# The drain of a 24-layer pipeline and the first stage behind it: fixed per-engine orders and a sigmoid from an exponential

**Profiler page.** The page is one execution under the profiler, slowest core; times in us unless marked ns, Lnnn a source line. Parts: engine busy times, 40 slices in busy tenths (PEclk is TensorE's granted clock), DMA queues, the critical chain, the costliest instruction groups (busy, mean ns, idle before and its releaser), DMA issues.

```text
span 1352.3 us, 45061 instructions
## 1 busy us (share of the span) xinstructions
PE 1248.5 (92%) x18014; PEld 894.3 (66%) x18014; DVE 973.5 (72%) x2472; ACT 930.2 (69%) x2301; POOL 745.0 (55%) x753
## 2 busy tenths in 40 slices
PE   6999978999999999999999999999978789999887
PEld 5777734666777677667776777677766667775543
DVE  3666647888888888888888888888864545654766
ACT  5777745677777777777777777777766566653981
POOL 3444437888878888878778877877751033000000
PEclk9999988999999999999999999999999889999998
DMA  4000032222224322432243224322310200000000
GB/s 201 1 2 1 1 106 65 69 65 58 64 61 124 79 62 66 123 75 61 61 125 80 62 61 123 79 63 61 89 36 1 107 1 17 6 0 1 1 1 16
DMA packets 68319, 76.95 MB, mean 57 GB/s; under 512 B 14864, under 2 KB 62992, under 8 KB 67600
## 3 DMA queue, kind: packets, MB, share of 16 engines
q1 hardware_dynamic: 68112, 74.07, 20.5%
HBM read 26.31 MB, written 0.52 MB: 20 GB/s over the span
## 4 chain that ended last, share of the span: by engine, by line
PE 44%; ACT 21%; DVE 20%; issue 10%; POOL 3%; DMA 0%; SPq 0%; DVEq 0%; ACTq 0%; POOLq 0%
ACT slot L1991 4%; PE banks L778 3%; PE banks L763 3%; PE banks L392 2%; DVE arena L1203 2%; DVE arena L1204 2%; DVE small L1212 2%; PE banks L421 2%; DVE small L1213 2%; PE banks L406 2%; DVE arena L1205 2%; DVE arena L1225 2%; PE banks L697 2%; PE banks L686 2%; PE banks L677 2%
## 5 line engine op out<-in xcount | busy, mean ns | idle before, releaser
L1417 POOL TENSOR_TENSOR arena<-arena,small 128x512 f32<-128x512 f32 x96 | 100.1, 1042 | 152.8 <-DVE small L1227 152.8
L997 ACT ACTIVATE arena<-banks 128x512 f32<-128x512 f32 x96 | 57.4, 598 | 143.5 <-PE banks L714 143.2
L1203 DVE TENSOR_TENSOR arena<-banks,rotary 128x512 f32<-128x512 f32 x192 | 131.7, 686 | 32.5 <-ACT arena L967 18.4
L1392 POOL TENSOR_TENSOR arena<-arena 128x512 f32<-128x512 f32 x96 | 122.5, 1276 | 36.3 <-DVE arena L1205 36.2
L763 PE MATMUL banks<-arena 64*64 64x32 f32 x6144 | 112.3, 220 | 16.9 <-issue 8.4
L1397 POOL TENSOR_TENSOR arena<-arena 128x512 f32<-128x512 f32 x96 | 122.6, 1277 | 1.7 <-DVE arena L1205 1.7
L763 PEld LDWEIGHTS banks<-arena 64*64 64x64 f32 x6144 | 100.2, 134 | 29.0 <-ACT arena L1019 13.0
L564 POOL TENSOR_TENSOR arena<-arena,small 128x512 f32<-128x512 f32 x64 | 66.5, 1039 | 88.3 <-DVE small L498 88.3
L677 PE MATMUL banks<-slot,z 128*128 128x512 f32 x192 | 101.9, 613 | 6.5 <-DVE z L1342 3.4
L778 PE MATMUL banks<-arena,slot 128*128 128x128 f32 x768 | 104.1, 279 | 1.3 <-ACT arena L1027 1.2
L1404 POOL TENSOR_TENSOR arena<-arena,small 128x512 f32<-128x512 f32 x96 | 100.5, 1047 | 1.7 <-ACT small L1007 1.7
(11 more groups left out here) (333 smaller groups left out, 3324.9 us busy)
## 6 DMA issues: line engine op xcount, KB each, us to landing
arena<-arena SPq DMA_DIRECT2D x576, 64.0 KB, 2.0
slot<-in_pack_dram SPq DMA_DIRECT2D x28, 339.5 KB
arena<-arena SPq DMA_DIRECT2D x288, 32.0 KB, 1.9
slot<-in_pack_dram SPq DMA_DIRECT2D x2, 2713.5 KB
slot<-in_pack_dram SPq DMA_DIRECT2D x1, 3525.5 KB
slot<-in_pack_dram SPq DMA_DIRECT2D x1, 2316.5 KB
slot<-in_pack_dram SPq DMA_DIRECT2D x4, 337.0 KB
slot<-in_pack_dram SPq DMA_DIRECT2D x7, 158.0 KB
```

What stands on the lines that cost most here:

```text
L1203: e.tensor_tensor(rot, made, cos, ALU.mult)
L1392: e.tensor_tensor(m.rot_q[u % ROTS], m.rot_q[u % ROTS], m.sin_q[u % 2], ALU.add).then_inc(s["q_added"], 1)
```

**Timings so far.**

| what | value |
|---|---|
| time, median of 3 runs | 1362.94 us (1359.32 to 1362.99) |
| the profiled execution | 1354.34 us, its span 1352.3 us |
| PE busy | 1248.5 us (92% of the span) |
| DVE busy | 973.5 us (72%) |
| ACT busy | 930.2 us (69%) |
| POOL busy | 745.0 us (55%) |

**Computes.**

```python
x = x + tanh(g_xattn[0]) * L0_xattn(layernorm(x), ctx)
x = x + tanh(g_ffn[0])   * L0_ffn(layernorm(x))          # six layers: local attention, then a gated FFN
x = x + tanh(g_xattn[1]) * L1_xattn(layernorm(x), ctx)
x = x + tanh(g_ffn[1])   * L1_ffn(layernorm(x))          # begins with logits = x @ proj, then entmax15
...                                                      # two more pairs

def L1_xattn(char_emb, subword_emb):
    char2sub = softmax(Q_char @ K_sub.T * scale) @ V_sub      # head 0
    sub2char = softmax(Q_sub @ K_char.T * scale) @ V_char     # head 1
    gate = sigmoid(concat([char2sub, sub2char]) @ Wg.T + bg)
    return gate * char2sub + (1 - gate) * sub2char
```

**Patch.** The slots behind the last unit are gone (`LOCAL_SLOTS = UNITS`). In their place each engine gets one program, `pe_drain`, `act_drain`, `dve_drain`, `pool_drain`, in which every remaining step of the local layers, the whole second cross attention of all batches, the mix, and the layer norms and logits of the next part are written out one after the other, with the waits each needs and with the PSUM bank as an argument. All eight banks are used by any step, and each batch has head, value, result and layer norm buffers of its own. The mathematics of the steps stays, but for the mix: the gate came from `tanh` (half of it plus a half), and now comes from `exp(-z)`, a sum with 1 and a reciprocal. The six idle matmuls in the wait for the last batch's mix go, and so do the two activation table loads around the `tanh`; those around the GELU stay. Cut to its core:

```diff
-LOCAL_SLOTS = UNITS + RENEW - 3
+LOCAL_SLOTS = UNITS
...
-L1_BANKS = ((QB, KB, TB), (QB, KB, TB), (VB, PB, S0), (QB, KB, TB))
-MIX_BANKS = (FB, S1, S0, TB)
...
-def pe_l1_turn(e, s, m, b, k):
-    into, p = l1_banks(m, b)[0 if k else 2], m.l1_heads[b][k][2]
-    e.wait_ge(s["at_normalised"], 2 * b + k + 1)
-    if k == 0 and b == 0:
-        e.wait_ge(s["k_kept"], UNITS)
-    if k == 0 and b == 2:
-        e.wait_ge(s["y_added"], UNITS)
...
+def pe_l1_turn(e, s, m, bank, b, k):
+    p = m.l1_heads[b][k][2]
...
+def pe_drain(e, s, m):
+    e.wait_ge(s["xn_scaled"], 22)
+    pe_end_last_gate(e, s, m, m.bank[FB], 21)
+    e.wait_ge(s["q_products"], 96)
+    pe_end_centre(e, s, m, m.bank[QB], m.x[0])
...
+    e.wait_ge(s["y_added"], 96)
+    pe_end_centre(e, s, m, m.bank[KB], m.zs[3])
+    pe_l1_turn(e, s, m, m.bank[PB], 0, 0)
+    pe_l1_turn(e, s, m, m.bank[VB], 0, 1)
+    e.wait_ge(s["ln_squared"], 35)
+    pe_end_var(e, s, m, m.bank[KB], ln_views(m.ln_local)[0])
+    e.wait_ge(s["ln_out"], 34)
+    pe_l1_xqk(e, s, m, m.bank[S1], 2)
+    pe_l1_turn(e, s, m, m.bank[TB], 1, 0)
+    pe_l1_xv(e, s, m, m.bank[S0], 1)
+    pe_l1_xv(e, s, m, m.bank[QB], 2)
...
+    pe_l1_values(e, s, m, m.bank[S0], 3)
+    e.wait_ge(s["l1x_done"], 3)
+    pe_end_centre(e, s, m, m.bank[TB], m.x[2])
+    e.wait_ge(s["found_kept"], 4)
+    pe_mix(e, s, m, m.bank[KB], 3)
+    e.wait_ge(s["ln_squared"], 39)
+    pe_end_var(e, s, m, m.bank[TB], ln_views(m.l1_ln[2])[0])
+    e.wait_ge(s["l1x_done"], 4)
+    pe_end_centre(e, s, m, m.bank[S1], m.x[3])
+    e.wait_ge(s["ln_out"], 39)
+    pe_l1f_logits(e, s, m, 2)
+    e.wait_ge(s["ln_squared"], 40)
+    pe_end_var(e, s, m, m.bank[S1], ln_views(m.l1_ln[3])[0])
+    e.wait_ge(s["ln_out"], 40)
+    pe_l1f_logits(e, s, m, 3)
...
-def act_mix(e, s, m, b):
-    e.wait_ge(s["mix_made"], b + 1)
-    e.wait_ge(s["half_ready"], 1)
-    e.activation(m.mix_gate[b], m.bank[MIX_BANKS[b]][:, 0:N], ACT.Tanh, bias=m.router_stat[0][:, 0:1],
-                 scale=0.5).then_inc(s["mix_tanh"], 1)
+def act_mix(e, s, m, bank, b):
+    e.activation(m.mix_gate[b], bank[:, 0:N], ACT.Exp, bias=m.router_stat[0][:, 0:1], scale=-1.0).then_inc(s["mix_tanh"], 1)
...
-    half_gate = m.router_stat[0][:, 1:2]
-    e.wait_ge(s["mix_tanh"], b + 1)
     e.wait_ge(s["dve_link"], carried)
-    e.scalar_tensor_tensor(out=m.mix_diff[b], in0=m.mix_gate[b], scalar=1.0, in1=m.mix_diff[b], op0=ALU.add,
-                           op1=ALU.mult).then_inc(s["dve_link"], 1)
+    e.tensor_scalar(m.mix_gate[b], m.mix_gate[b], 1.0, None, ALU.add).then_inc(s["dve_link"], 1)
+    e.wait_ge(s["dve_link"], link.next())
+    e.reciprocal(m.mix_gate[b], m.mix_gate[b]).then_inc(s["dve_link"], 1)
+    e.wait_ge(s["dve_link"], link.next())
+    e.tensor_tensor(m.mix_diff[b], m.mix_gate[b], m.mix_diff[b], ALU.mult).then_inc(s["dve_link"], 1)
     e.wait_ge(s["dve_link"], link.next())
-    e.scalar_tensor_tensor(out=m.x[b], in0=m.mix_diff[b], scalar=half_gate, in1=m.x[b], op0=ALU.mult,
+    e.scalar_tensor_tensor(out=m.x[b], in0=m.mix_diff[b], scalar=m.gates[:, 1:2], in1=m.x[b], op0=ALU.mult,
                            op1=ALU.add).then_inc(s["l1x_done"], 1)
...
 def act_tail(e, s, m):
-    act_l1_ctx(e, s, m, 3)
...
-    e.preload_act_table_set("exp_and_others")
...
-    act_mix(e, s, m, 3)
-    e.preload_act_table_set("natural_log_exp_and_others")
-    for b in range(B - 1):
-        act_ln_rstd(e, s, LN_L1F + b, ln_views(m.ln_tail[b]), m.bank[MIX_BANKS[b]], m.eps)
...
             pe_cross0(e, s, m)
             pe_local(e, s, m)
+            pe_drain(e, s, m)
             pe_tail(e, s, m)
```

More of the change, by code:

```diff
@@ L178, in __init__, with cols, heads @@
         self.kT = take(UP * (PAD + N), 4)
[L179 to L187, removed]
-        half = 2 * N + 2 * BANK
[L190 to L195, removed]
+        def cols(start, n):
+            return arena[:, start:start + n]
+        def heads(first, second):
+            return [(cols(i, N), cols(i + N, N), cols(i + 2 * N, BANK), cols(i + 2 * N + BANK, BANK)) for i in (first, second)]
+        half = 2 * N + 2 * BANK
+        windows, turned, keys, spare = 1024, 12288, 22272, 26880
+        free, kept = windows + 2560 - 1024, 7168
+        self.l1_heads = [heads(spare, keys), heads(turned, turned + half), heads(free, free + half), heads(kept, kept + half)]
+        self.l1_v = [cols(i, BANK) for i in (keys + half, turned + 2 * half, free + 2 * half, kept + 2 * half)]
+        self.found = [cols(i, BANK) for i in (windows, turned + 2 * half + BANK, free + 2 * half + BANK, kept + 2 * half + BANK)]
+        self.l1_ln = [cols(i, BANK) for i in (windows + BANK, windows + 1024, free + 2 * half + 2 * BANK, kept + 2 * half + 2 * BANK)]
+        self.mix_gate = [self.l1_heads[b][0][2][:, 0:N] for b in range(B)]
+        self.mix_diff = [self.l1_heads[b][0][2][:, N:2 * N] for b in range(B)]
         self.local_small = [small[:, 256 + 64 * i:320 + 64 * i] for i in range(4)]
@@ new lines, in pe_end_scores @@
+def pe_end_scores(e, s, m, u):
+    lb, stage, b, t, half = unit_of(u)
+    qT, kT = split(m.qT[u % 2], UP), split(m.kT[(lb % 2) * 2 + half], UP)
+    for r in range(UP):
+        for i in range(4):
+            for z in range(2):
+                rows = slice(z * DH, (z + 1) * DH)
+                at = t * P + i * WINDOW
+                made = e.matmul(m.bank[S0 + z][i * WINDOW:(i + 1) * WINDOW, r * SPAN:(r + 1) * SPAN],
+                                qT[rows, r, i * WINDOW:(i + 1) * WINDOW], kT[rows, r, at:at + SPAN], start=True,
+                                stop=True, skip_group_check=True)
+    made.then_inc(s["scored"], 1)
@@ new lines, in pe_end_turn_weights, with pe_end_weighted @@
+def pe_end_turn_weights(e, s, m, u):
+    for k in range(UP):
+        made = e.transpose(m.bank[PB][:, k * P:(k + 1) * P], m.e[u % ES][:, k * P:(k + 1) * P], m.ident)
+    made.then_inc(s["p_turned"], 1)
+def pe_end_weighted(e, s, m, u):
+    v, pT = m.v64[u % 6].rearrange("p (i k d) -> p i k d", i=4, k=UP), m.pT[u % 2]
+    for c in range(2):
+        for i in range(4):
+            for y in range(2):
+                k = 2 * c + y
+                at, to = k * P + i * WINDOW, c * P + i * WINDOW
+                for x in range(2):
+                    rows = slice(x * DH, (x + 1) * DH)
+                    made = e.matmul(m.bank[PB if x else VB][y * DH:(y + 1) * DH, to:to + WINDOW], v[rows, i, k, :],
+                                    pT[rows, at:at + WINDOW], start=True, stop=True, skip_group_check=True)
+    made.then_inc(s["o_made"], 1)
@@ new lines, in pe_end_out, with pe_end_centre, pe_end_var @@
+def pe_end_out(e, s, m, u):
+    lb, stage, b, t, half = unit_of(u)
+    wo, oT = m.W(stage, "Wo"), m.oT[u % 2]
+    for k in range(UP):
+        c = half * UP + k
+        made = e.matmul(m.bank[S0][:, N:N + P], wo[:, c * D:(c + 1) * D], oT[:, k * P:(k + 1) * P], start=(k == 0),
+                        stop=(k == UP - 1), skip_group_check=True)
+    made.then_inc(s["y_made"], 1)
+def pe_end_centre(e, s, m, bank, src):
+    pe_ln_centre(e, s, m, bank, src)
+def pe_end_var(e, s, m, bank, square):
+    e.matmul(bank[:, N:2 * N], m.mean, square, start=True, stop=True, skip_group_check=True).then_inc(s["ln_var"], 1)
@@ new lines, in pe_l1_scores @@
+def pe_l1_scores(e, s, m, bank, b, k):
+    qT, kT, p, pT = m.l1_heads[b][k]
+    for t in range(NT):
+        made = e.matmul(bank[:, t * N:(t + 1) * N], qT[:, t * P:(t + 1) * P], kT, start=True, stop=True, skip_group_check=True)
+    made.then_inc(s["at_scored"], 1)
+def pe_l1_turn(e, s, m, bank, b, k):
+    p = m.l1_heads[b][k][2]
+    for i in range(NT):
+        for t in range(NT):
+            made = e.transpose(bank[:, i * N + t * P:i * N + (t + 1) * P], p[:, t * N + i * P:t * N + (i + 1) * P], m.ident)
+    made.then_inc(s["at_turned"], 1)
@@ new lines, in pe_l1f_logits @@
+def pe_l1f_logits(e, s, m, b):
+    for t in range(NT):
+        made = e.matmul(m.bank[2 * b][:, t * E1:(t + 1) * E1], m.xn[b][:, t * P:(t + 1) * P], m.W(7, "proj"),
+                        start=True, stop=True, skip_group_check=True)
+    made.then_inc(s["m1_logits"], 1)
+def pe_drain(e, s, m):
[3 more added lines that the diff above has]
+    pe_end_centre(e, s, m, m.bank[QB], m.x[0])
+    e.wait_ge(s["masked"], 93)
+    e.wait_ge(s["k_kept"], 94)
+    pe_end_scores(e, s, m, 93)
+    e.wait_ge(s["slot1_loaded"], loaded(7))
+    pe_l1_ctx(e, s, m, m.bank[KB], 0)
+    pe_end_turn_query(e, s, m, 94)
+    e.wait_ge(s["o_kept"], 91)
+    e.wait_ge(s["masked"], 94)
+    pe_end_out(e, s, m, 90)
+    e.wait_ge(s["k_rotated"], 95)
+    e.wait_ge(s["q_kept"], 95)
+    pe_end_turn_key(e, s, m, 94)
+    e.wait_ge(s["normalised"], 92)
+    pe_end_turn_weights(e, s, m, 91)
+    e.wait_ge(s["gate2_kept"], 22)
+    pe_end_gates(e, s, m, m.bank[FB], 21)
+    e.wait_ge(s["y_added"], 91)
+    e.wait_ge(s["k_kept"], 95)
+    pe_end_scores(e, s, m, 94)
+    e.wait_ge(s["q_rotated"], 96)
+    pe_end_turn_query(e, s, m, 95)
```

(184 more changed lines are left out.)

796 lines of the change are left out of this document (484 added, 312 removed).

**Estimate beforehand.** It took chains between engines, in an order that lets TensorE wait, to bound the drain. Overlap 10 us plus chain end 2 us made 12 us, so 1362.94 - 12 = 1351 us, range 1342 to 1360 us.

**After the run.** The kernel now needs 1.6% less time.

The kernel after takes 1340.11 us (median of 4 executions, 1339.89 to 1342.84); the kernel before, in the same session, 1362.97 us (1359.32 to 1364.23). The ratio is 0.984, with a 95% interval of 0.982 to 0.986. A second session gave 1339.12 us and a ratio of 0.986 (0.982 to 0.989). The mean is 1359.8 us for 59 later executions of before and 1339.7 us for 10 of after, these four and six later ones: 20 us less.

A forecast was written before the change was run, and what follows sets the result against it.

The forecast's parts named there:

- What binds: Three 30 us stretches where the change acts: chains between engines bind, in an order that leaves TensorE idle 20.5 of 90 us.
- 8.1 us of waits for the transposes: TensorE's largest wait, in four places, for the normalised weights' transposes; other batches' work could run there instead.
- The size of the overlap: Longer overlap of batches takes back about half of TensorE's idle time, 10 us; the matmuls themselves stay.
- the idle 20.5 us: TensorE's idle time in the 90 us of three stretches where the change acts, taken as the bound of the gain.
- The end of the chain: Last gate's activation to last batch's logits, 6.8 us: table load of 1.28 us goes, VectorE adds 0.84 us; 2 us net win.
- the two terms: 10 us from the longer overlap of batches plus 2 us net from the end of the chain.
- The other side: Fixed order stalls behind one late step: TensorE's idle time grows by a quarter, end wins nothing, 1368 us; chance of slower 0.09.

**Why the prediction was wrong.**

The change took about 20 us off the kernel (1359.8 to 1339.7 us on average; 22.9 us by the first medians); I had forecast 12 us and 1351 us. Below, the drain is the stretch from the second half of the last update of batch 2's `x` in the local layers to the start of the last batch's logits. It went from 110.8 to 93.3 us (means of three profiles each).

The main cause of the gain is the new order, with the banks and buffers that it needs and without the six idle matmuls: TensorE works through the waits of the old one. With the old tanh mix put back into the new order the drain took 88.7 us, against 110.8 us in the old order, 22 us less. With the new mix on both sides it took 93.3 us against 115.3 us, again 22 us less. The new mix costs 4.5 to 4.6 us of the drain in either order.

- **What binds.** I said that TensorE is the busiest engine but stands idle for chains between the engines, and that another order could cover the idle time. That was right. Its idle time in the drain fell from 24.0 to 11.9 us (means of three profiles each). Waits for the normalised weights put back into three places of the new order cost 10.2 us of the drain. The own buffers alone, in the old order, changed nothing (ratio 1.002, the same 8.1 us of waits for the transposes), and the new mix alone in the old order gave no gain (ratio 1.002).
- **The size of the overlap: the step that failed.** I took half of the idle 20.5 us, 10 us, and put the change of TensorE's own time at nothing ("the matmuls themselves stay"). The order gave 22 us. With the tanh on both sides 24.0 - 8.8 = 15.2 us of it are idle time, and 86.84 - 79.95 = 6.9 us are busy time of TensorE. One part of these 6.9 us is the clock. By the clock records of the traces TensorE worked at its lower level, 0.50, for 10.9 us of the old drain (6.5, 9.7 and 16.4 us) and for 3.2 us of the new one with the tanh. Work at that level takes twice as long (0.85 us in place of 0.43 us for a pair of passes), so the clock makes (10.9 - 3.2) / 2 = 3.8 us of the 6.9, by estimate. The six idle matmuls that the change drops make at most 1.7 us, by the old trace. What makes the rest, 1.4 us or more, no run shows.
- **The clock is the smaller part.** The mean granted clock of the drain is 0.95 in both kernels. The kernel as changed worked 6.9 us of its drain at the lower level (6.8, 5.7 and 8.1 us), more than with the tanh; so of the 5.4 us that TensorE's busy time fell (86.8 to 81.4 us) only (10.9 - 6.9) / 2 = 2.0 us are clock. Nor does a wait lower it each time: between 1000 and 1030 us of the first old profile TensorE stood idle for 6.4 us at a clock of 1.00; the same work with the same idle time had a mean clock of 0.94 in each of the two other old profiles. Waits put into a dense stretch did lower it: of the three put back into the new order two took time, together 4.8 us; TensorE then had 0.66 of its clock in the 10 us behind the first, where it has 1.00 without it, and about half of the 10.2 us was busy time.
- **One profile for the kernel.** I read the old drain from one execution, at 1354.3 us, and took the sum off a median of 1362.9 us. The old drain took 108.6, 110.1 and 113.8 us in three profiles, with a mean clock of 0.97, 0.95 and 0.93; the new one 93.7, 93.2 and 93.1 us. The idle time of the three old drains is the same within 0.5 us; they differ by where the clock fell, and the first profile was the quick case. The Trainium skill (TensorE: Matmul & The Clock Gate, "What's actually happening") says that the number of slow matmuls at a kernel's start differs from run to run of one kernel; the three drains show the like in the middle of one.
- **The end of the chain.** I expected 2 us from the last batch's mix and layer norm, with a table load of 1.28 us gone. The end did not win: from the last gate's activation to the last logits it took 6.8 us before and 7.3 us after. I had priced the new operations of VectorE at 0.42 us each; the reciprocal of a 128x256 tile takes 1.75 us. And I had counted one mix where four stand in the queue: those of batches 0 and 1 hold up the last batch's layer norm, and behind the waits for them the clock fell to 0.50. With the sum and the reciprocal replaced by a logarithm and an exponential on ScalarE the drain took 86.2 us instead of 93.3 us, and the kernel 1334.3 us on average.
- **Luck.** Between the first two profiles the span fell by 11.6 us, close to my 12. That is chance: the drain alone fell by 14.9 us there. And the two terms erred to opposite sides, the overlap by 12 us too little and the mix by 4.6 us of loss in place of 2 us of gain.
- **The other side.** I had feared that one late step in a fixed order stalls all behind it. This happens (TensorE now waits 8.2 us for the mix) but costs less than what was gained.

What stays open: the drain and what lies behind it account for 17.5 - 1.1 = 16.4 us of the 20 us. In the profiles another 2.5 us lie ahead of the drain, where the code is the same, and where single profiles of all kernels range from 979.7 to 990.4 us; I take that for chance, which three profiles of each kernel don't show. The times fit that: 1.4 us more for each 0.001 less of mean clock over the whole kernel, and at the same mean clock the kernel after is 17.5 us faster. Free banks without the new order, and the six idle matmuls alone, were not tried.

**What to carry to other kernels.**

Where an engine that is nearly always busy stands in short waits, price a better order by more than the idle time. Of the 22 us here 15 were idle time, and an estimated 4 the clock that TensorE lost behind some of its waits. Put into a dense stretch, waits of 4.8 us cost 10.2 us; but 30 us of the old drain with 6.4 us of idle time kept the full clock in one execution and not in two others. So read the granted clock by stretches before and after, and do not infer it from the idle time. Before a sum is made from one profile, look at the spread of the executions and at their granted clocks. And price an operation from a row of the same operation at the same size: the reciprocal was four times its neighbours, and an exponential and a logarithm on an engine with room (ScalarE, busy 63 of 94 us) were cheaper.

**What the runs showed of the hardware that was not expected.**

- A reciprocal on VectorE takes 1.753 us for 128x256 f32 and about 0.15 us for 128x2, against 0.29 us for adding a constant and 0.42 us for a product of two tiles of 128x256.
- The time of one and the same program lies close to a line against its mean granted clock: over 59 executions 1.4 us for each 0.001, from 1351 to 1367 us, with 1.7 us (standard deviation) beside the line.
- Idle matmuls that nothing reads, put into waits of 1.5 to 2.5 us, held the clock at 1.00 over the 16 us around the last logits, where it was 0.79 without them, and what follows took 260.4 us in place of 262.3 us (one profile each; the kernel's time, 1336.2 against 1334.3 us on average, does not show it).
